# Second graph attention of a four-layer GNN: the transposed one-hot compared from broadcast targets in bf16, scores in three bf16 parts, the one-hot by edge moved to ScalarE

### Which function is being tuned?

```python
emb = (node_feats @ W.T).reshape(n, HEADS, HFD)          # 8 heads x 16
left = jnp.einsum('nhc,ch->nh', emb, a_left)
right = jnp.einsum('nhc,ch->nh', emb, a_right)
e = left[src] + right[dst]
e = jnp.where(e >= 0, e, NEG_SLOPE * e)
w = jnp.exp(e)
denom = jax.ops.segment_sum(w, dst, num_segments=n)
attn = w / denom[dst]
msg = emb[src] * attn[:, :, None]
out = jax.ops.segment_sum(msg, dst, num_segments=n)
out = out.reshape(n, HEADS * HFD) + bias
```

### What was edited?

In the second attention nothing is transposed any more. The target numbers of a block are brought from DRAM, broadcast to all 128 partitions (256 KB), and VectorE compares them with each partition's node number, which gives the one-hot by target at once, in bf16. The target scores are split once into three bf16 parts that add up to the f32 value; the take multiplies bf16 by bf16 into 24 columns, and VectorE adds the three parts. ScalarE makes the f32 one-hot by edge for the sum, as relu(1 - (index - target)^2). The aims are loaded by ScalarE's DMA queue. Message, sum and addition move one step later. The first stage's SyncE also copies the targets to `dst_d_dram` when they come sorted.

```diff
@@ edge_mlp, SyncE
             with sp.If(unsorted < 1):
                 for n in range(AHEAD):
                     sp.sem_inc(s_r[n], 16)
+                sp.dma_start(g.dst_d_dram[0:N_EDGES], args["dst"]).then_inc(s_same, 16)
                 pipeline(sp, [(0, load_run), (0, load_source)])
+                sp.wait_ge(s_same, 16)
@@ attention_sum
-        hot = [c.sb(f"hot{b}", [P, TILES, P]) for b in range(UNROLL)]
+        hot = [c.sb(f"hot{b}", [P, TILES, P]) for b in range(NEAR)]          # NEAR = 8
+        gap = [c.sb(f"gap{b}", [P, TILES, P]) for b in range(2)]
+        aim = [c.sb(f"aim{b}", [P, BLOCK], I32) for b in range(NEAR)]
-        hot_t = [c.sb(f"hot_t{b}", [P, BLOCK]) for b in range(2)]
-        tgt = [c.sb(f"tgt{b}", [P, 2, T]) for b in range(UNROLL)]
+        hot_t = [c.sb(f"hot_t{b}", [P, BLOCK], BF16) for b in range(RING)]
+        parts, rest = c.sb("parts", [P, N_BINS, 3, T], BF16), c.sb("rest", [P, N_BINS, T])
+        tgt = [c.sb(f"tgt{b}", [P, 2, 3 * T], BF16) for b in range(UNROLL)]
@@ ScalarE
+            def load_aim(k, q, b):
+                ge(act, s_hot_t, k - (NEAR - 1))
+                bring_aims(act, g.dst_d_dram, starts, aim[b % NEAR], MIXED[k], s_aim[b % NEAR])
             def bring_tgt(k, q, b):
...
-                    ins = act.copy(tgt[b][:, h:h + 1, :], g.tgt[:, bass.ds(a, 1), 0:T])
+                    ins = act.copy(tgt[b][:, h:h + 1, :], parts[:].rearrange("p a c h -> p a (c h)")[:, bass.ds(a, 1), :])
-            def turned(k, q, b):
-                act.wait_ge(s_turn, k + 1)
-                ge(act, s_t, k - 1)
-                act.copy(hot_t[b % 2][:], p_hot[b % 2][:]).then_inc(s_turned, 1)
+            def measure_gap(k, q, b):
+                ge(act, s_hot, k - 1)
+                for t in real_tiles(MIXED[k]):
+                    at = MIXED[k] * TILES + t
+                    ins = act.activation(gap[b % 2][:, t, :], g.iota[:], ACT.Square, scale=-1.0,
+                                         bias=g.rec_d[:, at:at + 1, 1].bitcast(F32))
+                ins.then_inc(s_gap, 1)
+            def make_hot(k, q, b):
+                act.wait_ge(s_gap, k + 1)
+                ge(act, s_sum, k - (NEAR - 1))
+                here = tile_slice(MIXED[k])
+                act.activation(hot[b % NEAR][:, here], gap[b % 2][:, here], ACT.Relu, scale=-1.0, bias=1.0).then_inc(s_hot, 1)
-            pipeline(act, [(0, bring_tgt), (3, turned), (5, weight)])
+            pipeline(act, [(6, weight), (0, load_aim), (3, bring_tgt), (5, measure_gap), (6, make_hot)])
@@ TensorE
-            def turn(k, q, b):
...
-                    mm = pe.transpose(p_hot[b % 2][:, t * P:(t + 1) * P], hot[b][:, t, :], g.ident[:])
             def take(k, q, b):
...
-                    mm = pe.matmul(p_t[b % 2][:, t * T:(t + 1) * T], hot_t[b % 2][:, t * P:(t + 1) * P],
+                    mm = pe.matmul(p_t[b % 2][:, t * 3 * T:(t + 1) * 3 * T], hot_t[b % RING][:, t * P:(t + 1) * P],
                                    tgt[b][:, t // HALF_TILES, :], start=True, stop=True)
-            pipeline(pe, [(3, take), (1, turn), (5, mm_sum)])
+            pipeline(pe, [(1, take), (6, mm_sum)])
@@ VectorE
-                v.tensor_tensor(hot[b][:], iota.unsqueeze(1).broadcast_to([P, TILES, P]), rec_f(g.rec_d, MIXED[k]),
-                                ALU.is_equal).then_inc(s_hot, 1)
+            three_parts(v, Chain(v, s_split), parts[:], rest[:], g.tgt[:, :, 0:T])
+            def make_hot_t(k, q, b):
+                v.wait_ge(s_aim[b % NEAR], 32 * (k // NEAR + 1))
+                ge(v, s_t, k - (RING - 1))
+                for h in range(2):
+                    ins = aimed(v, g, hot_t[b % RING], aim[b % NEAR], MIXED[k], h)
+                ins.then_inc(s_hot_t, 1)
@@ VectorE, score
-                v.tensor_tensor(x, row[b][:, here, :, f], there, ALU.add).then_inc(s_read, 1)
+                v.tensor_reduce(x, there, AX.X, ALU.add).then_inc(s_read, 1)
                 v.wait_ge(s_read, k + 1)
+                v.tensor_tensor(x, row[b][:, here, :, f], x, ALU.add).then_inc(s_term, 1)
+                v.wait_ge(s_term, k + 1)
                 v.scalar_tensor_tensor(x, x, 0.2, x, ALU.mult, ALU.max).then_inc(s_val, 1)
...
-            unrolled([(0, make_hot), (3, score), (4, message),
-                      (6, add_sum(nc, v, g, g.bin_d, p_sum, W, 2, s_sum, s_acc, s_tick))],
+            unrolled([(0, make_hot_t), (3, score), (5, message),
+                      (7, add_sum(nc, v, g, g.bin_d, p_sum, W, 2, s_sum, s_acc, s_tick))],
```

More of the change, by code:

```diff
@@ L1157, in _ @@
             sp.wait_ge(s_word, 16 * EARLY_RUNS)
-def rec_f(rec, o):
-    return rec[:, o * TILES:(o + 1) * TILES, 1:2].bitcast(F32).broadcast_to([P, TILES, P])
 def ge(eng, sem, value):
@@ L1273, in edge_mlp @@
         s_x = c.sems("x", N_BLOCKS - N_MAIN)
-        s_loc, s_hot_t, s_q, s_neg, s_ord, s_res, s_src = (
-            c.sem(n) for n in "loc hot_t q neg ord res src".split())
+        s_loc, s_hot_t, s_q, s_neg, s_ord, s_res, s_src, s_same = (
+            c.sem(n) for n in "loc hot_t q neg ord res src same".split())
         g.source = [g.H[0:SORT_P].rearrange("p a f -> p (a f)")[:, n * SORT_J:(n + 1) * SORT_J].bitcast(I32) for n in range(4)]
@@ L1553, in _ @@
                      source_words(v, g, s_ord, s_res, s_src), 4)
-RING = 4
+RING, NEAR = 4, 8
 def half_sum(bank, h, width):
@@ L2107, in attention_sum @@
     with Core(nc, "att") as c:
-        hot = [c.sb(f"hot{b}", [P, TILES, P]) for b in range(UNROLL)]
+        hot = [c.sb(f"hot{b}", [P, TILES, P]) for b in range(NEAR)]
+        gap = [c.sb(f"gap{b}", [P, TILES, P]) for b in range(2)]
+        aim = [c.sb(f"aim{b}", [P, BLOCK], I32) for b in range(NEAR)]
         row = [c.sb(f"row{b}", [P, TILES, heads, f + 1]) for b in range(UNROLL)]
-        hot_t = [c.sb(f"hot_t{b}", [P, BLOCK]) for b in range(2)]
-        tgt = [c.sb(f"tgt{b}", [P, 2, T]) for b in range(UNROLL)]
+        hot_t = [c.sb(f"hot_t{b}", [P, BLOCK], BF16) for b in range(RING)]
+        parts, rest = c.sb("parts", [P, N_BINS, 3, T], BF16), c.sb("rest", [P, N_BINS, T])
+        tgt = [c.sb(f"tgt{b}", [P, 2, 3 * T], BF16) for b in range(UNROLL)]
         val = [c.sb(f"val{b}", [P, TILES, heads]) for b in range(UNROLL)]
-        p_hot = [c.ps(f"hot{b}") for b in range(2)]
         p_t = [c.ps(f"t{b}") for b in range(2)]
         p_sum = [c.ps(f"sum{b}") for b in range(2)]
-        p_iota, p_wgt = c.ps("iota"), c.ps("wgt")
-        iota, wgt = p_iota[:, 0:P], p_wgt[:, 0:TILES * heads].rearrange("p (t h) -> p t h", t=TILES)
+        p_wgt = c.ps("wgt")
+        wgt = p_wgt[:, 0:TILES * heads].rearrange("p (t h) -> p t h", t=TILES)
         s_g, s_tick = c.sems("g", UNROLL), c.sem("tick")
-        (s_hot, s_turn, s_turned, s_tgt, s_t, s_read, s_val, s_wgt, s_msg, s_sum, s_acc) = (
-            c.sem(n) for n in "hot turn turned tgt t read val wgt msg sum acc".split())
-        s_mrg, s_out, s_swap, s_iota, s_in, s_wall = (c.sem(n) for n in "mrg out swap iota in wall".split())
+        (s_split, s_hot_t, s_gap, s_hot, s_tgt, s_t, s_read, s_term, s_val, s_wgt, s_msg, s_sum, s_acc) = (
+            c.sem(n) for n in "split hot_t gap hot tgt t read term val wgt msg sum acc".split())
+        s_aim = c.sems("aim", NEAR)
+        s_mrg, s_out, s_swap, s_in, s_wall = (c.sem(n) for n in "mrg out swap in wall".split())
         g.bases, g.coef = c.sb("bases", [D, N_BASES, D]), c.sb("coef", [P, N_REL * N_BASES])
@@ L2141, in _ @@
             bins = halves_of(nc, ACTE, g.bin_d, MIXED, N_BINS - 1)
+            starts = starts_of(nc, ACTE, g.start)
+            def load_aim(k, q, b):
+                ge(act, s_hot_t, k - (NEAR - 1))
+                bring_aims(act, g.dst_d_dram, starts, aim[b % NEAR], MIXED[k], s_aim[b % NEAR])
             def bring_tgt(k, q, b):
@@ L2145, in bring_tgt @@
                 tick(act, s_tick)
+                if k == 0:
+                    act.wait_ge(s_split, 5)
                 for h, a in bins(k):
-                    ins = act.copy(tgt[b][:, h:h + 1, :], g.tgt[:, bass.ds(a, 1), 0:T])
+                    ins = act.copy(tgt[b][:, h:h + 1, :], parts[:].rearrange("p a c h -> p a (c h)")[:, bass.ds(a, 1), :])
                 ins.then_inc(s_tgt, 1)
-            def turned(k, q, b):
-                act.wait_ge(s_turn, k + 1)
-                ge(act, s_t, k - 1)
-                act.copy(hot_t[b % 2][:], p_hot[b % 2][:]).then_inc(s_turned, 1)
+            def measure_gap(k, q, b):
[10 more added lines that the diff above has]
+                act.activation(hot[b % NEAR][:, here], gap[b % 2][:, here], ACT.Relu, scale=-1.0, bias=1.0).then_inc(s_hot, 1)
             def weight(k, q, b):
@@ L2159, in weight @@
                 act.activation(wgt[:, here], val[b][:, here], ACT.Exp).then_inc(s_wgt, 1)
-            pipeline(act, [(0, bring_tgt), (3, turned), (5, weight)])
+            pipeline(act, [(6, weight), (0, load_aim), (3, bring_tgt), (5, measure_gap), (6, make_hot)])
         @block.tensor
         def _(pe):
```

(25 more changed lines are left out.)

### What did one profiled run look like?

The page is one execution under the profiler, slowest core; times in us unless marked ns, Lnnn a source line. Parts: engine busy times, 40 slices in busy tenths (PEclk is TensorE's granted clock), DMA queues, the critical chain, the costliest instruction groups (busy, mean ns, idle before and its releaser), DMA issues. The chain is left out here.

```text
span 4466.4 us, 63695 instructions
## 1 busy us (share of the span) xinstructions
PE 3023.3 (68%) x17204; PEld 2335.1 (52%) x17204; DVE 2395.5 (54%) x7686; ACT 1252.8 (28%) x3859; POOL 3124.1 (70%) x3260
## 2 busy tenths in 40 slices
PE   4999999999244454454549888889978444444444
PEld 2555555556234444444448877888864333333333
DVE  6676666655456676667756666666565211111110
ACT  4333333334344444454531111111123000000000
POOL 4777777776577777777437777777760777777776
PEclk8999999999555555555555555555559555555555
DMA  4644444431334444444212333332227322222222
GB/s 97 143 95 93 94 92 94 94 87 30 105 100 107 111 106 106 105 112 103 46 46 61 75 74 79 83 88 61 56 47 242 55 53 52 53 53 53 53 53 62
DMA packets 418284, 370.29 MB, mean 83 GB/s; under 512 B 287216, under 2 KB 321658, under 8 KB 414603
## 3 DMA queue, kind: packets, MB, share of 16 engines
q0 software_dynamic: 103168, 178.48, 18.1%
q1 hardware_dynamic: 311304, 187.65, 15.9%
q10 hardware_dynamic: 3456, 0.01, 0.0%
HBM read 317.35 MB, written 33.83 MB: 79 GB/s over the span
## 5 line engine op out<-in xcount | busy, mean ns | idle before, releaser
L1221 POOL DMA_INDIRECT rel_row<-tab,words_in x806 | 760.5, 943 | 363.3 <-issue 243.8
L1221 POOL DMA_INDIRECT mlp_row<-tab,rec_d x806 | 784.4, 973 | 294.4 <-issue 244.4
L1221 POOL DMA_INDIRECT gat_row<-tab,rec_d x806 | 778.9, 966 | 265.6 <-issue 241.4
L1221 POOL DMA_INDIRECT att_row<-tab,rec_d x806 | 779.6, 967 | 255.7 <-issue 244.1
L1673 PE MATMUL rel_ps_acc<-rel_row,rel_hot 128*128 128x128 f32 x1612 | 415.0, 438 | 586.3 <-DMA rel_row<-tab,words_in 568.1
L1673 PEld LDWEIGHTS rel_ps_acc<-rel_row,rel_hot 128*128 128x128 f32 x1612 | 356.0, 325 | 645.2 <-issue 645.2
L1956 PE MATMUL gat_ps_sum<-gat_row,gat_hot 128*128 128x136 f32 x1612 | 406.2, 427 | 276.4 <-DVE gat_row L2027 250.8
L1713 DVE TENSOR_TENSOR rel_hot<-rel_ps_iota,rel_local 128x512 f32<-128x512 f32 (+1 forms) x208 | 138.5, 674 | 794.5 <-PE rel_ps_acc L1673 794.5
L2186 PE MATMUL att_ps_sum<-att_row,att_hot 128*128 128x136 f32 x1612 | 435.4, 450 | 108.8 <-DVE acc L1598 104.4
L1956 PEld LDWEIGHTS gat_ps_sum<-gat_row,gat_hot 128*128 128x128 f32 x1612 | 350.2, 310 | 301.2 <-issue 264.3
L2186 PEld LDWEIGHTS att_ps_sum<-att_row,att_hot 128*128 128x128 f32 x1612 | 370.5, 326 | 185.8 <-DVE acc L1598 181.3
(11 more groups left out here) (282 smaller groups left out, 5287.9 us busy)
## 6 DMA issues: line engine op xcount, KB each, us to landing
mlp_aim<-in_dst SPq DMA_DIRECT2D x195, 256.0 KB
gat_aim<-in_dst SPq DMA_DIRECT2D x195, 256.0 KB
tab<-n_stage SPq DMA_DIRECT2D x25, 1024.0 KB
mlp_row<-in_edge_attr SPq DMA_DIRECT2D x390, 64.0 KB
mlp_row<-tab,rec_d POOLq DMA_INDIRECT x806
gat_row<-tab,rec_d POOLq DMA_INDIRECT x806, 2.6
att_row<-tab,rec_d POOLq DMA_INDIRECT x806
rel_row<-tab,words_in POOLq DMA_INDIRECT x806
```

What stands on the lines that cost most here:

```text
L1221: gp.indirect_dma_start(row[b][:, t, :], None, table, bass.IndirectOffsetOnAxis(offsets(order[k], t), axis=0)).then_inc(s_g[b], 16)
```

### How fast was the old version?

| | |
|---|---|
| median of 3 runs | 4469.44 us (4467.84 to 4478.08) |
| profiled execution, its own time | 4468.15 us |
| span in the profile | 4466.4 us |
| mean granted TensorE clock | 0.655 |
| busy: PE / DVE / ACT / POOL | 3023.3 / 2395.5 / 1252.8 / 3124.1 us |
| gathers of the second attention, first to last start | 2305.1 to 3328.7 us |

### What did the forecast say?

GpSimd's row gathers were taken to bound the kernel, so the sum began at zero; 5 us of gather disturbance and 1 us for the closing blocks were added. The forecast was 4475 us, range 4462 to 4490.

### Did it help?

Run time went up by 0.78%.

The changed kernel takes 4505.38 us (4501.55 to 4506.33), the kernel before 4469.36 us on the same chip: a ratio of 1.0078, with a 95% interval of 1.0067 to 1.0089. It is 36 us slower, where 4475 us and at most 4490 were forecast.

What follows compares the result with a forecast made beforehand.

Steps and rivals of the forecast that it cites:

- paced by GpSimd's gathers: Second attention: GpSimd issues 806 gathers one at a time, 1023.6 us in all, 1.27 us each; time removed elsewhere saves nothing.
- The copy of the targets in the first stage: First stage: the 400 KB copy of targets lies beside gathers that have slack, so no time was added for it.
- the price of the gathers' disturbance: Second attention: 967 against 943 ns a gather makes 19 us of disturbance; new comparisons add a quarter of that, 5 us.
- 966 ns beside such comparisons: First attention: gathers beside those comparisons show 966 ns, read in support of a small added disturbance in the second attention.
- the closing blocks: End of the second attention: more VectorE work per 2.5 us gather pair and one step more of lag, 0 to 4 us, taken as 1.
- The way to a slower time: Second attention: comparisons and copied targets disturb gathers in full and closing blocks lag, giving 4492 us; chance of slower 0.15.
- The comparison: VectorE in the second attention: 392 comparisons of 366 ns, 143 us, in exchange for 142 us of removed work.
- the one-hot on ScalarE: ScalarE in the second attention takes the one-hot work, 258 and 129 us as in the first attention.
- some 480 us: ScalarE in the second attention: busy time rises from 205 to some 480 us of 1025, so it does not set the pace.

### Why was the prediction wrong?

**What held.** The stage was said to be paced by GpSimd's gathers, and it was: 806 gathers issued one after another by GpSimd pace the stage, and taking 471 us of busy time off TensorE in it (908 to 437) brought nothing. ScalarE at 434 of 1025 us and VectorE at 685 kept pace in the main blocks; GpSimd waited 0.6 us for them. The copy of the targets in the first stage cost nothing that shows: its gathers ran from 63.1 to 1091.0 us, before from 64.3 to 1093.0.

**The step that failed: the price of the gathers' disturbance.** The prediction compared 967 ns a gather in this stage with 943 in the last one, called the difference of 19 us the disturbance by VectorE's work, and put the change's share at a quarter of it, 5 us, as if it grew with the amount of new work. It measured 23.8 us, and it does not follow the amount. What lengthens a gather here is nearly always a VectorE operation of the word merge or the relation weights that is in flight as the gather starts: 38.0 of the 42.6 us of lengthening after the change, 17.7 of 19.3 before. These operations did not change. In the kernel before they happened to stand well: VectorE starts each block at a landing, 2.6 us after the start of the block's last gather, which put the pair of merge operations between and just behind the starts. The change moved them in two ways, each enough alone. With only the target loads added to the kernel before, a gather took 993 ns and the kernel 4490.6 us; with only 0.29 us of waited copy ahead of the score, 1009 ns and 4509.0 us. With both undone in the changed kernel (targets loaded for the first eight blocks only, the score made from one of the three parts), all comparisons in place, it was 965 ns and 4471.4 us, against 4468.9 for the kernel before. And a delay of about 0.65 us cost less than one of 0.29: 4489.3 us. So the main cause of the slower time is the place of unchanged VectorE work against the gathers' starts, 23.8 of 37.7 us.

The first attention, whose 966 ns beside such comparisons was taken as a sign that they add little, has its long gathers from something else: 15.5 of its 18.8 us of lengthening fall on 25 gathers that met a scan (`tensor_tensor_scan`, 1.21 us long), and no merge or weight operation runs in it. There the comparisons cost 1.9 us. It could show that they are cheap, which they are, but not what moving the merge costs.

**The second miss: the closing blocks.** They were priced at 0 to 4 us, taken as 1, for VectorE's longer step and one step more of lag. They cost 12.9. VectorE was the engine looked at; ScalarE was, by its timeline, the one that filled. In the main blocks it had room, but a closing block lasts two gathers, 2.5 us, and its loads with addresses from registers take ScalarE 2.05 us of issue in place of 0.52 us, which no row of busy time counts. Nine closing steps in a row took 3.66 us each, 3.06 without the loads and 2.81 in the kernel before. The closing stretch of 25.4 us was 16.4 without the loads and 15.4 without the longer score too. So 9.0 of the 12.9 us come with the loads and 1.0 with the longer score; that the loads act by their issue is read from ScalarE's timeline, and the last 2.9 us were not taken apart.

**The way to a slower time** was named, comparisons and copied targets disturbing the gathers and lagging closing blocks, but priced at 4492 us with 0.15 for slower. The comparisons had next to no part in it (1.7 us by the timelines). The copied targets had, but through later and more scattered landings, and neither these nor the longer score's shift of the merge were in the sum.

**Terms that had their size.** The comparison took 364 ns where 366 was read from the first attention, the one-hot on ScalarE 389 and 613 ns where 395 and 620 were read. ScalarE was busy for 434 of 1025 us where some 480 was reckoned; 787 of the 806 gathers lie in that stretch.

### What carries over to other kernels?

Where GpSimd issues software DMAs back to back and sets the pace, read how long each one takes and what VectorE has in flight as it starts; if the mean is well over the median, the place of VectorE's long SBUF work is a term of the time (above all with two inputs in SBUF, but the merge's one-input `tensor_scalar` cost gathers too), and a harmless edit elsewhere (0.29 us in a score, a load that shifts landings) can move it, in these runs by 20 to 40 us. Before crediting or blaming the new work itself, add a pure delay and the pure traffic to the old kernel. And price the short blocks at the end of a pipeline by each engine's step with its issue time, since their period is half of the main one's.

### What did the runs show of the hardware that was not expected?

- A VectorE `tensor_tensor` on f32 with both inputs in SBUF, 0.69 us long, held a GpSimd gather that started during it by what it still ran 0.13 us after the gather's start: 67 of 70 such gathers in the kernel before with 0.29 us of waited copy ahead of the score, 20.3 us in all. When such an operation started within the first 0.47 us of a gather, the gather took its usual 0.94 us: 308 cases in the eight kernels with no other such operation running, none lengthened by more than 0.02 us. The comparison with one input from PSUM in the kernel before was in flight at that point in 39 gathers and lengthened none.
- A `tensor_scalar` on 1024 f32 columns, one input and output in SBUF, 0.75 us long, also held a gather that was already running. In all 53 cases in the eight kernels in which it started 0.13 to 0.467 us into a gather, the gather became longer, by 0.05 to 0.39 us. Started at 0.473 us or later, it left the gather alone and was longer itself: 0.985 us where it started at 0.473 us, 0.841 us at 0.618.
- 256 KB of broadcast loads per 5 us block delayed the landing of 128-row gathers, by the start of the waiting score, from 2.64 to 3.56 us, and widened its quartiles from 0.15 to 0.68 us. Some 0.2 us of it may be the longer gathers' own, since without loads, but with gathers of 1009 ns, the waiting operation began at 2.86 us.
- The cost of a delay on VectorE was not monotone: 0, 0.29 and about 0.65 us gave 4468.5 to 4469.4, 4509.0 and 4489.3 us.
